# Local attention scores: the mask added by four products on quarters of the matmul array instead of two on all of it

**Profiler page.** The page is one execution under the profiler, slowest core; times in us unless marked ns, Lnnn a source line. Parts: engine busy times, 40 slices in busy tenths (PEclk is TensorE's granted clock), DMA queues, the critical chain, the costliest instruction groups (busy, mean ns, idle before and its releaser), DMA issues. The chain is left out here.

```text
span 608.9 us, 9755 instructions
## 1 busy us (share of the span) xinstructions
PE 533.6 (88%) x3857; PEld 348.6 (57%) x3858; DVE 387.9 (64%) x891; ACT 261.4 (43%) x571; POOL 131.6 (22%) x153
## 2 busy tenths in 40 slices
PE   5899687877889899999989889989889889978897
PEld 3546355545663546666654546667764466667754
DVE  5787868778485765545776779924453499544452
ACT  2164564424246232222136365456653445366641
POOL 4731202300100100000131157830010177500010
PEclk9999769677899899999999999989999999989999
DMA  8400000000000000000150000500000000500000
GB/s 297 188 2 1 1 2 0 1 0 0 2 1 2 0 1 1 1 1 0 42 213 1 0 1 0 120 5 2 2 2 0 1 1 8 117 1 3 2 1 36
DMA packets 6088, 16.09 MB, mean 26 GB/s; under 512 B 2144, under 2 KB 3177, under 8 KB 5274
## 3 DMA queue, kind: packets, MB, share of 16 engines
q1 hardware_dynamic: 6042, 15.46, 8.0%
HBM read 11.20 MB, written 0.52 MB: 19 GB/s over the span
## 5 line engine op out<-in xcount | busy, mean ns | idle before, releaser
L392 POOL TENSOR_TENSOR rstd<-veps,neg_half 128x4 f32<-128x4 f32 x20 | 20.8, 1041 | 359.7 <-DVE veps L357 359.7
L1596 POOL TENSOR_TENSOR rotAbuf<-qnbuf,wdT_buf 128x512 f32<-128x512 f32 x32 | 47.7, 1512 | 41.4 <-issue 29.6
L1630 PE MATMUL bank<-late_buf,yT 128*128 128x512 f32 x96 | 44.7, 600 | 7.4 <-ACT yT L1766 4.4
L1484 ACT ACTIVATE big<-bank,w_mb 128x512 f32<-128x512 f32 x32 | 22.0, 687 | 59.5 <-PE bank L1424 59.5
L1544 DVE SCALAR_TENSOR_TENSOR big<-bank,w_mb,big 128x512 f32<-128x512 f32 x32 | 24.0, 750 | 33.0 <-ACT big L1484 33.0
L1833 ACT ACTIVATE prT<-bank,mx 128x128 f32<-128x128 f32 x128 | 34.5, 394 | 11.6 <-DVE mx L1920 11.6
L1904 DVE TENSOR_TENSOR rotBbuf<-qnbuf,wtmp 128x512 f32<-128x512 f32 x32 | 39.2, 1265 | 0.1
L1920 DVE TENSOR_REDUCE mx<-bank 128x4 f32<-128x512 f32 x32 | 20.6, 686 | 27.8 <-PE bank L1692 27.8
L750 DVE TENSOR_REDUCE qnbuf<-bank 128x8 f32<-128x616 f32 (+1 forms) x36 | 35.4, 1012 | 3.0 <-PE bank L550 2.1
L1461 PEld LDWEIGHTS bank<-late_buf,big 128*128 128x128 f32 x256 | 30.6, 192 | 6.6 <-issue 6.5
L1424 PE MATMUL bank<-yT,late_buf 128*128 128x512 f32 x64 | 33.6, 607 | 0.0
(11 more groups left out here) (303 smaller groups left out, 1181.3 us busy)
## 6 DMA issues: line engine op xcount, KB each, us to landing
late_buf<-in_mL SPq DMA_DIRECT2D x3, 1024.0 KB
big<-big SPq DMA_DIRECT2D x4, 520.0 KB, 5.7
big<-big SPq DMA_DIRECT2D x4, 390.0 KB, 3.8
late_buf<-in_lLqkv SPq DMA_DIRECT2D x1, 1536.0 KB, 6.6
w_keys<-in_keys SPq DMA_DIRECT2D x1, 979.5 KB
w_query<-in_query SPq DMA_DIRECT2D x1, 768.0 KB, 7.0
late_buf<-in_lLw SPq DMA_DIRECT2D x1, 682.0 KB, 8.6
X<-in_x SPq DMA_DIRECT2D x2, 256.0 KB, 5.2
```

What stands on the lines that cost most here:

```text
L1596: gp.tensor_tensor(rotA[b][:, a, :, :], qn[b][:, a, :, :], tabC[:, t, a:a + 1, :].to_broadcast([P, LH, LD]), ALU.mult)\
L1630: ins = te.matmul(bank[b][j][:, :], yT[b][:, t * P:(t + 1) * P], W["lLqkv"][:, l, j * LHD:(j + 1) * LHD], start=True, stop=True)
```

**Starting point.**

- median of 3 executions: 610.69 us (610.56 to 613.72)
- profiled execution, its own time: 610.68 us
- span of the profile: 608.9 us
- PE busy, all of the span: 533.6 us (88%)
- PE weight loads: 348.6 us (57%)
- DVE busy: 387.9 us (64%)
- ACT busy: 261.4 us (43%)
- POOL busy: 131.6 us (22%)
- the mask products (L1685): 32 of 379 ns each
- the score products (L1692): 512 instructions of 269 ns each

**Computes.**

```python
def local_attention(q, k, v):           # b, h, n, d
    w = n // WINDOW                     # WINDOW = 64
    bq = q.reshape(b, h, w, WINDOW, d) * QK_SCALE
    bk, bv = (look_around(bk), look_around(bv))     # the window before, then its own: 128 keys
    sim = jnp.einsum('bhwid,bhwjd->bhwij', bq, bk)
    mask = (i < j) | (i > j + WINDOW) | (j == -1)
    sim = jnp.where(mask, -jnp.finfo(sim.dtype).max, sim)
    attn = jax.nn.softmax(sim, axis=-1)
    out = jnp.einsum('bhwij,bhwjd->bhwid', attn, bv)

for l in range(2):
    # token shift, h @ wqkv, l2norm, rotary, local_attention, @ wo; then a gated MLP
    x = _layer(x, wqkv[l], ...)
```

**Modification.** The two mask products of a tile and sample, each of 128 x 128 weights and 512 columns, become four of 64 x 64 weights and 512 columns. The product of quarter (f, w) takes rows f*64 to f*64 + 63 of the identity and of a mask, and writes query rows w*64 to w*64 + 63 of bank f. Since each query row of the mask repeats for both windows of a later tile, any 64 rows of mask 1 serve; for the first tile the two windows' masks differ, and a third mask holds the first with its halves exchanged. The order (w, then f) is that of the score products behind them.

```diff
--- before.py
+++ after.py
@@ -108,7 +108,7 @@
         lens_f = sb("lens_f", [P, B])
         ident = W["ident"]
         ident16 = sb("ident16", [P, P], BF16)
-        mask16 = sb("mask16", [P, 2, P], BF16)
+        mask16 = sb("mask16", [P, 3, P], BF16)
         ones_row = sb("ones_row", [64, P])
         ones_sq = sb("ones_sq", [P, P])
         neg_half = sb("neg_half", [P, 16])
@@ -1680,10 +1680,13 @@
                 else:
                     pe.wait_ge(loc_ready, 1)
                     pe.wait_ge(qkT_sb[b], NT * (l + 1))
-                first = min(t, 1)
-                for f in range(2):
-                    te.matmul(bank[b][f][:, :], ident16[:, :], mask16[:, first:first + 1, :].to_broadcast([P, FH, P]),
-                              start=True, stop=False)
+                for w in range(2):
+                    for f in range(2):
+
+                        r = slice(f * LD, (f + 1) * LD)
+                        m = 1 if t else 0 if f == w else 2
+                        te.matmul(bank[b][f][w * WIN:(w + 1) * WIN, :], ident16[r, r],
+                                  mask16[r, m:m + 1, :].to_broadcast([LD, FH, P]), start=True, stop=False)
                 for c in range(FH):
                     for w in range(2):
                         at = t * P + w * WIN
@@ -2236,6 +2239,7 @@
     j = np.arange(P)[None, :]
     seen = (j >= i % WIN) & (j <= i % WIN + WIN)
     m = np.stack([np.where(seen & (j + i // WIN * WIN >= WIN), 0.0, MASKED), np.where(seen, 0.0, MASKED)], 1)
+    m = np.concatenate([m, np.roll(m[:, :1], WIN, 0)], 1)
     A["lLmask"] = m.astype(f)
 
     A["lLsh"] = np.stack([np.eye(P, k=1), np.eye(P, k=1 - P)], 1).astype(f)
```

**Effect.** New time over old: 0.9877, so faster.

| | before | changed |
|---|---|---|
| median of six executions each | 612.94 us | 606.7 us |
| ratio of the two, 95% interval | | 0.9877 (0.9834 to 0.992) |
| profiled execution, its own time | 610.68 us | 605.0 us |
| span of the profile | 608.9 us | 603.2 us |
| PE busy | 533.6 us | 525.7 us |

The account below looks back on a forecast made before the run. PE was taken as close to the bound in local attention. 14 calls x 0.23 us = 3.2 us gained, all else nothing: 610.7 - 3.2 = 607.5 us, range 605.8 to 609.6.

Parts of the forecast that it names:

- the number of calls: Local attention: both samples in tiles 1 to 3, only sample 0 in the first; 7 calls a layer, 14 in all.
- the price of one call: Mask products in each call of `scores`: about 0.30 us where two took 0.53, so 0.23 us gained.
- the switch between shapes of the array: Around the mask products: changing from whole array to quarters is paid before the mask instead of behind it, counted as nothing.
- PE's clock: Somewhere in the kernel, a little more idling might lower the clock; a smaller risk, given no size.
- Whether the quarters overlap: Mask products on quarters run beside each other, 3.6 times as dense, judged from 128-column scores against transposes.
- The rival: Long mask streams don't overlap: a call takes 1.07 us, 0.54 more, total 618.2 us; chance of slower 0.07.
- the price of one mask product: Whole-array mask product of 512 columns: 0.267 us; four of these over 3.6 give about 0.30 us.
- the idle time of 0.35 us: Tiles 1 to 3, DVE before sample 1's maxima: scores come 0.46 us earlier, DVE's previous work 0.23, so slack just covers it.

**Why the prediction fell short.**

The forecast was 3.2 us less: 14 calls of the mask products on the path, each 0.23 us shorter, and nothing for anything else. The first comparison measured 7.5 us less, which is 603.2 us from 610.7 and below the forecast range of 605.8 to 609.6. The mechanism of the direct gain and the number of calls were right. The step that failed is the price of one call, 0.23 us where it measured 0.29, together with two terms put at nothing, the switch between shapes of the array and PE's clock.

The main cause of the gain is the change's direct effect on TensorE (PE): four mask products of 64 x 64 weights on the quarters of the array stream side by side and take 0.24 us a call where two on the whole array took 0.53. With PE kept from idling in both kernels, so that the clock was full throughout, the attention went from 49.79 to 47.76 us in the first layer and from 49.77 to 47.77 us in the second: 4.03 us of the whole. A second cause, which the forecast left out, is PE's clock: in the second layer the kernel before runs 3.4 or 6.8 us at 1.2 GHz and the changed one none, which was worth 51.05 - 49.77 = 1.28 us in one trace of the kernel before and 52.63 - 49.77 = 2.86 us in the other. Between the first two profiled executions the two causes are all of it but 0.4 us: 1.97 us in the first layer's attention, where both run 3.4 us at the lower clock, and 3.29 in the second, of 5.7 us in all.

- **Whether the quarters overlap** was judged from the scores, whose instructions on quarters start 3.6 times as densely as transposes on the whole array. That was right. Adding the mask a second time raised the group from 0.24 to 0.46 us, so a round of four streams of 512 columns costs 0.22 us, as much as one such product on the whole array takes to the start of the next (422.10 - 421.88 = 0.22). The rival, streams that run after each other and 7.5 us lost, didn't happen. The Trainium skill says the same in TensorEngine Tiling (Array Packing), under "Tiling Modes": in 64 x 64 mode the array is four tiles, and its overview calls them independent. The trace agrees, with four streams in the 0.22 us of one.

- **The size of the term** was too small: 0.23 us gained per call against 4.03 / 14 = 0.29 measured. The step that failed is the price of one mask product, 0.53 / 2 = 0.267 us. That half contains the switch from the whole array to quarters, which the pair pays once: the first product took 0.22 us to the start of the second, and 0.31 us passed from there to the scores, 0.09 more. Four products at 0.22 us, divided by the density of 3.6, come to the 0.24 us that the group takes; four at 0.267 us came to 0.30. So the density of the short score products (128 columns) misled little here: a further round of long ones at 0.22 us is about 4 times as dense as the whole array.

- **The switch between whole array and quarters** was said to be paid ahead of the mask instead of behind it, and its difference was put at nothing. For sample 0 it did move: the step from transposes to mask grew from 0.93 to 1.02 us, so its call gained 0.20 us up to the start of the scores. For sample 1, where value products on half-width weights come first, nothing was paid ahead (0.62 us from values to mask, then 0.61), so the step from values to scores shrank from 1.16 to 0.85 us, 0.31 gained. Each call also gained about 0.05 us between scores and values (1.03, then 0.98), a term that the forecast did not have; the trace shows beside it that the scores' first weight loads now start with the mask's streams, 0.2 us ahead of the scores, but no run isolates that as the cause. So in a call of sample 0 the errors nearly cancelled (0.29 less for the group, 0.09 more ahead of it and 0.05 less behind it make 0.25 us, against 0.23 forecast), which is luck, and the call of sample 1 carries the miss. Sum per tile: 0.25 + 0.36, which is within rounding the 0.60 us between the tile rounds, 11.69 and 11.09 us.

- **The number of calls** on the path, 14, was right: 3 x 0.60 us for the later tiles and 0.22 us for the first (from the last transposes of k to the first values, 7.61 us, then 7.39) make 2.0 us a layer, as measured, and adding the mask twice cost 1.49 us in the first layer, 7 times 0.21. So was the point that the idle time of 0.35 us, which VectorE (DVE) had ahead of sample 1's maxima, covers it. Now that slack is 0: sample 1's maxima start with no idle time before them, and a further gain on PE ahead of them should not come through in full, which no run tested.

- **The clock** stood in the forecast only as a small risk of a slower kernel. It acted the other way, and the trace of before had the sign of it: in the first tile of each layer PE waits 0.40 and 1.41 us for the exponentials and 0.86 us for the copies behind them, and then runs 32 value instructions in 2.00 us that take 1.17 us at full clock. With unused products in those waits all four stretches ran at full clock, three of which show a fall without them, so the idling is a condition of it. The changed kernel idles at least as long there (0.65, 1.41 and 0.86 us) and its clock stays up in layer 2 in both its traces; with quarters in layer 1 only, it stays up as well. What goes with it is the position. Six traces without unused products, read by their clock records:

| kernel | attention of layer 1 | from layer 1's fall to the start of layer 2's attention | fall in layer 2 |
|---|---|---|---|
| before | 51.25 us | 122.6 us | 3.4 us |
| before, again | 51.18 us | 122.7 us | 6.8 us |
| mask added twice | 50.77 us | 122.0 us | 3.4 us |
| changed | 49.28 us | 120.8 us | none |
| changed, again | 49.22 us | 120.8 us | none |
| quarters in layer 1 only | 49.26 us | 120.8 us | none |

 In the three with a fall in layer 2 it began 129.7 us after layer 1's, though the work of layer 2 stood at different places: the fall came 7.0 to 7.7 us behind its start. So the 2 us saved in layer 1 appear to have carried the waits of layer 2 to where the same idling brings no fall. That the fall goes with this distance is shown by six traces, one execution each; why it does was not isolated. The Trainium skill, TensorE: Matmul & The Clock Gate, in its part on the clock gate, says that the clock has these two levels, that recent activity of PE releases the higher one, and that the same kernel can meet the transition at different points in different runs. The trace agrees with the two levels (0.50 and 1.00), and two executions of the kernel before agree with the last: the clock came back 3.4 us after its fall in one and 6.8 us after it in the other.

- **What stays open.** Direct gain and one fall make 4.0 + 1.3 = 5.3 us. The first comparison gave 7.5 us (5 to 10), and one with the changed kernel run again 3.3 us (0.9 to 5.8); 5.3 lies in both, and neither says more. About 2 us of the first comparison are thus not shown to come from the change, and that the second lies near the forecast of 3.2 us does not bear the forecast out. The attention of layer 1 began anywhere from 398.7 to 405.3 us in the eight traces, ahead of any line that the change touches on PE. Two parts of that scatter can be read in them. The two that began latest, at 404.1 and 405.3 us, had run 61.4 us at the lower clock by then, the other six 44.4 to 51.2 us. And three of those six began at 401.1 to 401.4 us instead of 398.7 to 399.2, with the first products of an earlier layer (L550) starting at 22.2 to 22.5 us instead of 20.2 to 20.5. Why either differs from execution to execution stays open.

**What to carry to other kernels.**

A product with a block-diagonal or repeating weight matrix, such as an identity, can be cut into quarters that stream side by side; here the group went from 0.53 to 0.24 us. Price such a product from its own start to the start of the next of its kind, and keep the switch to another shape as a term of its own: here it was 0.09 us, and whether it moves or goes away depended on what ran ahead of the group. Count the calls on the path by following one round, and check the slack of the engine that comes next, because that sets where the gain ends. Look at the granted clock of each stretch before forecasting a small gain: here 2 us saved ahead of a stretch with waits went with whether its clock fell, and cutting both traces at the same instructions is what separated that from the work itself.

**What the runs showed of the hardware.**

- Four products of 512 bfloat16 columns on the quarters of the array cost 0.22 us a round, the same as one of 512 columns on the whole array. Two of those cost 0.53 us up to the scores, 0.09 us of it for the switch to quarters. Behind value products on half-width weights (128 x 64) the switch to quarters cost nothing more than the one to the whole array (0.61 us and 0.62).
- The same stretch of instructions repeats to 0.04 us when its clock is full (49.79, 49.77 and 49.78 us in two kernels; 47.76, 47.77, 47.76 and 47.73 us in two others), while a fall of 3.4 us to half clock costs it 1.3 to 1.5 us (51.05 and 51.25 against 49.8; 49.28 against 47.76) and one of 6.8 us costs it 2.9 us.
- Unused products in waits of 0.4 to 1.4 us, without being waited for by anything, took the fall away in both layers: for the kernel before that is a ratio of 0.9947 (0.9913 to 0.9981). They cost nothing themselves: with whole-array masks layer 2's attention took 49.77 us with them and 49.78 without, both at full clock.
